# Second graph attention: x loaded in five pieces between the broadcasts, low halves of the next weights on VectorE, sums inverted four at a time

### What is the reference?

```python
def gat_conv(x, src, dst, W, att_src, att_dst, bias, heads, out_ch):
    h = (x @ W).reshape(N, heads, out_ch)
    a_src = jnp.einsum('nhc,hc->nh', h, att_src)
    a_dst = jnp.einsum('nhc,hc->nh', h, att_dst)
    e = jax.nn.leaky_relu(a_src[src] + a_dst[dst], NEG_SLOPE)
    m = jax.ops.segment_max(e, dst, num_segments=N)
    ex = jnp.exp(e - m[dst])
    s = jax.ops.segment_sum(ex, dst, num_segments=N)
    alpha = ex / (s[dst] + 1e-16)
    return jax.ops.segment_sum(h[src] * alpha[:, :, None], dst, num_segments=N).reshape(N, -1) + bias

h = jax.nn.relu(gat_conv(x, src, dst, W1, att_src1, att_dst1, b1, 8, 128))
out = jax.nn.log_softmax(gat_conv(h, src, dst, W2, att_src2, att_dst2, b2, 8, 64), axis=1)
x = _layernorm(x + out)
# then, per layer of the next part: q, k, v = x @ Wq.T, x @ Wk.T, x @ Wv.T and attention over the same edges
```

### What was edited?

`x` is loaded in five pieces of two tiles, each behind the broadcast of parts 3 to 7, and no longer as one load ahead of the broadcast of part 2. `Wk` of the next stage is loaded behind the broadcast of part 8; its casts by ScalarE move from the units from 88 on to those from 120 on. The subtraction that makes its low halves moves from GpSimd to VectorE, after VectorE's last unit. In the second layer the addition ahead of the reciprocal and the reciprocal itself are made for four units at once, every fourth unit, where it was two units, every second one.

```diff
--- before.py
+++ after.py
@@ -853,8 +853,9 @@
     CUT_AT = 56
     A = gat.EARLY
     LATER = PER + H * A
-    NEXT_AT, TOP_AT, EXP_AT, ADD_AT, ROOT_AT = PER + 8, LATER + 11, LATER + 13, LATER + 20, LATER + 27
+    NEXT_AT, TOP_AT, EXP_AT, ADD_AT, ROOT_AT = LATER + 8, LATER + 11, LATER + 13, LATER + 20, LATER + 27
     COLUMNS = 16
+    ROWS_FROM, NEXT_FROM = 3, 8
     KEPT2 = 6
     WIDTH = 2 * (w2.shape[1] // H)
     TAIL = 2 * T // 5
@@ -1009,13 +1010,17 @@
                 sp.dma_start(a_src_rows[i], rows[:]).then_inc(a_stored, 16)
             sp.wait_ge(a_stored, 32)
             load_pair(1, 1)
-            for a, b in row_parts(P):
-                sp.dma_start(gat.y[a:b], x.rearrange("(t p) d -> p t d", p=P)[a:b]).then_inc(rows_loaded, 16)
-            sp.dma_start(next_w[0][:], next_source).then_inc(next_loaded, 16)
             for part in range(2, 2 * H):
                 sp.wait_ge(ramp_done, first_unit(part - 1))
                 load_pair(1, part % H)
-            sp.wait_ge(rows_loaded, 32)
+                i = part - ROWS_FROM
+                if 0 <= i < T // 2:
+                    tiles = slice(2 * i, 2 * i + 2)
+                    for a, b in row_parts(P):
+                        sp.dma_start(gat.y[a:b, tiles], x.rearrange("(t p) d -> p t d", p=P)[a:b, tiles]).then_inc(rows_loaded, 16)
+                if part == NEXT_FROM:
+                    sp.dma_start(next_w[0][:], next_source).then_inc(next_loaded, 16)
+            sp.wait_ge(rows_loaded, 32 * (T // 2))
             sp.wait_ge(logs_stored, 32 * (2 * T - 2))
 
         @block.tensor
@@ -1270,12 +1275,6 @@
                 if n == ROOT_AT:
                     roots_early()
 
-        @block.gpsimd
-        def _(pool):
-            for c in range(NEXT):
-                pool.wait_ge(next_high_done, c + 1)
-                pool.tensor_tensor(next_w[2][:, c], next_w[0][:, c], next_w[1][:, c].bitcast(F32), ALU.subtract).then_inc(next_low_done, 1)
-
         @block.vector
         def _(dve):
             def ramp(u):
@@ -1309,15 +1308,19 @@
                 dve.wait_ge(sum_safe, u + 1)
                 dve.reciprocal(inverse[:, column(u)], sums_safe[:, column(u)]).then_inc(inverted, 1)
 
-            def safe_pair(u):
-                both = slice(u % COLUMNS, u % COLUMNS + 2)
-                dve.wait_ge(exp_done, u + 2)
-                dve.tensor_scalar(sums_safe[:, both], sums[:, both], TINY, None, ALU.add).then_inc(sum_safe, 2)
-
-            def invert_pair(u):
-                both = slice(u % COLUMNS, u % COLUMNS + 2)
-                dve.wait_ge(sum_safe, u + 2)
-                dve.reciprocal(inverse[:, both], sums_safe[:, both]).then_inc(inverted, 2)
+            def safe_four(u):
+                four = slice(u % COLUMNS, u % COLUMNS + 4)
+                dve.wait_ge(exp_done, u + 4)
+                dve.tensor_scalar(sums_safe[:, four], sums[:, four], TINY, None, ALU.add).then_inc(sum_safe, 4)
+
+            def invert_four(u):
+                four = slice(u % COLUMNS, u % COLUMNS + 4)
+                dve.wait_ge(sum_safe, u + 4)
+                dve.reciprocal(inverse[:, four], sums_safe[:, four]).then_inc(inverted, 4)
+
+            def lower_next(c):
+                dve.wait_ge(next_high_done, c + 1)
+                dve.tensor_tensor(next_w[2][:, c], next_w[0][:, c], next_w[1][:, c].bitcast(F32), ALU.subtract).then_inc(next_low_done, 1)
 
             def attend(layer):
                 ramp(layer * PER)
@@ -1328,14 +1331,14 @@
                         ramp(n + 2)
                     if live(0, n - 1) and layer == 0:
                         safe(n - 1)
-                    if live(1, n - 1) and n % 2 == 0:
-                        safe_pair(n - 2)
+                    if live(1, n - 1) and n % 4 == 0:
+                        safe_four(n - 4)
                     if live(layer, n + 1):
                         mask(n + 1)
                     if live(0, n - 1) and layer == 0:
                         invert(n - 1)
-                    if live(1, n - 1) and n % 2 == 0:
-                        invert_pair(n - 2)
+                    if live(1, n - 1) and n % 4 == 0:
+                        invert_four(n - 4)
                     if layer == 0 and CUT_AT <= n < CUT_AT + K:
                         lower_w(n - CUT_AT)
                     if layer == 1:
@@ -1364,7 +1367,7 @@
             def shift_early():
                 dve.wait_ge(max_done, A)
                 dve.wait_ge(logs_done, 1)
-                dve.wait_ge(rows_loaded, 32)
+                dve.wait_ge(rows_loaded, 32 * (T // 2))
                 dve.tensor_tensor(early_shift[:], early_max[:], early_logs[:], ALU.subtract).then_inc(shift_done, 1)
                 dve.wait_ge(shift_done, 1)
 
@@ -1417,6 +1420,8 @@
             dve.wait_ge(dst_done, T)
             dve.tensor_scalar(gap2[:], a_all[:, :, 1], 1.0 - NEG_SLOPE, None, ALU.mult).then_inc(gap_done, 1)
             attend(1)
+            for c in range(NEXT):
+                lower_next(c)
 
 
 class LayerBuffers:
```

### Where does the old version spend its time?

How to read it: one execution, slowest core, us unless ns; L and a number is a source line. 1 busy time by engine, 2 the same in 40 slices (tenths; PEclk the granted TensorE clock), 3 DMA queues, 4 the chain that set the end, 5 groups by cost and what they waited for, 6 DMA issues and landing times. The chain is left out here.

```text
span 1694.2 us, 35474 instructions
## 1 busy us (share of the span) xinstructions
PE 1540.7 (91%) x14602; PEld 1420.0 (84%) x14602; DVE 1263.5 (75%) x2117; ACT 1160.8 (69%) x2089; POOL 53.9 (3%) x67
## 2 busy tenths in 40 slices
PE   6899799999997888788989999998899899999882
PEld 3788799999985777787979999988898899999882
DVE  6996899989467999995437777766832677777577
ACT  3455788888755899897537888883433788888434
POOL 0000000000000100000000100000200000000030
PEclk9999799999997999999999999999899899999995
DMA  5113222300006222212231211104030021000402
GB/s 183 56 55 103 84 71 71 131 31 2 1 0 178 92 93 75 77 34 75 62 126 56 65 55 29 35 5 136 1 121 1 1 83 31 16 14 2 117 13 61
DMA packets 58515, 103.51 MB, mean 61 GB/s; under 512 B 15569, under 2 KB 33713, under 8 KB 58352
## 3 DMA queue, kind: packets, MB, share of 16 engines
q1 hardware_dynamic: 58352, 101.22, 19.3%
HBM read 75.74 MB, written 19.21 MB: 56 GB/s over the span
## 5 line engine op out<-in xcount | busy, mean ns | idle before, releaser
L2112 DVE CUSTOM_DVE_ANT_0 probs_att<-banks,logs_or_y 125x1250 f32<-125x1250 f32 x160 | 227.1, 1457 | 129.9 <-PE banks L2010 129.8
L1028 PE MATMUL banks<-ident,probs_gat 125*125 125x125 f32 x1600 | 215.7, 284 | 43.9 <-ACT probs_gat L1132 43.2
L1028 PEld LDWEIGHTS banks<-ident,probs_gat 125*125 125x125 f32 x1600 | 196.3, 197 | 54.7 <-ACT probs_gat L1132 54.5
L1132 ACT ACTIVATE probs_gat<-probs_gat,neg_max_gat 125x1250 f32<-125x1250 f32 x160 | 214.7, 1342 | 32.6 <-DVE neg_max_gat L1301 32.2
L1301 DVE CUSTOM_DVE_ANT_0 probs_gat<-probs_gat,log_counts 125x1250 f32<-125x1250 f32 x160 | 236.4, 1478 | 0.1
L2069 ACT COPY probs_t_att<-banks 125x500 f32<-125x500 f32 x400 | 200.0, 595 | 40.5 <-PE banks L2029 40.5
L2061 ACT ACTIVATE probs_att<-probs_att,neg_max_att 125x1250 f32<-125x1250 f32 x160 | 215.6, 1371 | 11.9 <-DVE neg_max_att L2112 11.9
L2029 PE MATMUL banks<-ident,probs_att 125*125 125x125 f32 x1600 | 197.7, 279 | 3.3 <-DVE neg_max_att L2112 3.3
L2029 PEld LDWEIGHTS banks<-ident,probs_att 125*125 125x125 f32 x1600 | 182.6, 190 | 16.9 <-issue 16.9
L2038 PE MATMUL banks<-probs_t_att,v_rows 125*64 125x125 f32 x3200 | 189.4, 272 | 5.3 <-ACT probs_t_att L2069 5.3
L1039 PE MATMUL banks<-h,probs_t_gat 125*125 125x128 f32 x1600 | 189.3, 274 | 0.0
(11 more groups left out here) (258 smaller groups left out, 2860.9 us busy)
## 6 DMA issues: line engine op xcount, KB each, us to landing
a_pair<-a_src_rows SPq DMA_DIRECT2D x46, 625.0 KB, 4.9
logs_or_y<-log_rows SPq DMA_DIRECT2D x20, 546.9 KB
w_rows<-in_L_gnn_W_dram SPq DMA_DIRECT2D x12, 512.0 KB, 6.7
log_counts<-counts_fr SPq DMA_DIRECT2D x50, 122.1 KB
x_cols<-feature_cols SPq DMA_DIRECT2D x2, 2500.0 KB
logs_or_y<-x_cols SPq DMA_DIRECT2D x10, 500.0 KB, 5.1
x_rows_sb<-in_x_dram SPq DMA_DIRECT2D x1, 2240.0 KB
x_rows<-x_rows_sb SPq DMA_DIRECT2D x10, 224.0 KB
```

The source lines that it names most:

```text
L1028: block_t = pe.transpose(turned(u)[:, i // 2, (i % 2) * P:(i % 2 + 1) * P], probs[:, u % PROBS, i * P:(i + 1) * P], k.ident[0:P, 0:P])
L1132: act.activation(probs[:, u % PROBS], probs[:, u % PROBS], ACT.Exp, scale=-1.0, bias=neg_max[:, column(u)], accum_out=sums[:, column(u)]). ...
L2112: dve.tensor_tensor_reduce(probs[:, u % SLOTS], scores(u % 2), logs[:, t % KEPT], -1.0, -FLOOR, ALU.add, ALU.min, neg_max[:, column(u)]).t ...
```

### What were the times without the change?

| what | before |
|---|---|
| time, median of 3 | 1696.76 us (1696.71 to 1698.37) |
| profiled execution | 1696.04 us, its span 1694.2 us |
| mean granted TensorE clock | 0.962 |
| busy over the span: PE, DVE, ACT, POOL | 91%, 75%, 69%, 3% |

### What was predicted before the run?

VectorE was taken to set the pace of the second attention (about 522 to 785 us). Savings of 4.8 + 4.3 + 2.9 - 0.75 = 11.2 us took 1696.8 to 1685.6; predicted 1686 us, 1682.5 to 1690.

### Did it help?

Change in run time: -0.71%.

| what | before | after |
|---|---|---|
| time, median of 5 each | 1698.27 us (1696.71 to 1700.70) | 1685.55 us (1684.72 to 1690.52) |
| profiled execution's span | 1694.2 us | 1682.9 us |
| mean granted TensorE clock | 0.962 | 0.964 |

The ratio is 0.9929, 95% interval 0.9915 to 0.9943: faster by 0.7%, 9.7 to 14.4 us.

The account below looks back on a forecast made before the run.

Parts of the forecast that it names:

- The wait for a broadcast: Second attention, third head's ramp: VectorE's 4.83 us wait for its broadcast, queued behind x and next weights, goes; 4.8 us.
- GpSimd's subtractions: Second attention: four masks that meet GpSimd's subtraction take 2.53 us instead of 1.45; moving it saves 4.3 us.
- Fewer small operations: Second attention, VectorE: 20 additions and 20 reciprocals dropped, each worth 0.07 us from start to start; 2.9 us.
- Nothing won by VectorE in the last 20 units: End of second attention: ScalarE is behind and no longer waits, so some 0.75 us of VectorE's saving is lost.
- The added subtractions cost nothing: VectorE's end of second attention: four subtractions, estimated at 0.7 us each, fit where it idles over 10 us.
- The moved casts cost nothing: Second attention: ScalarE's four casts of 0.65 us move to where it waits for masks, 5.6 us in 20; nothing taken.
- The granted clock might shift by a few us: Later stages: the shift might change their granted clock by a few us; named among the likelier smaller misses.

### Why was the prediction right?

It forecast 1686 us (1682.5 to 1690), 11.2 us less than before; 1685.55 us was measured, 12.7 us less by the medians (9.7 to 14.4) and 11.3 between the two profiled executions. **The main cause is that VectorE, which sets the pace of the second attention, lost 11 us from its line: a wait of 4.8 us for a transfer, 4.3 us by which GpSimd had lengthened four masks, and 2 us of small operations by unit 140.** The lead tells it, which is how much earlier the same mask starts than in the kernel before, both counted from the stage's first mask: at unit 140 it is 11.13 us. What happened to the time behind unit 140 is in part the clock's doing, and there the forecast was lucky.

- *The wait for a broadcast, 4.8 us.* Right. The ramp at unit 88 starts with no idle time before it, where it had waited 4.83 us. With the loads alone changed the lead at that unit was 4.82 us, and the kernel took 1690.4 us against 1696.5. What counts is that x and the next weights (2.6 and 1.0 MB) no longer stand ahead of the broadcast: with x in a single load, but behind a later broadcast, the kernel took 1685.7 us and VectorE waited for no transfer. The five pieces earn nothing that was measured.
- *GpSimd's subtractions, 4.3 us.* Right in size, and not only masks suffer. With the subtraction alone moved, no mask took over 1.46 us (2.53 before), the lead was 3.94 us, and the time 1692.0 us against 1696.5. Left on GpSimd but made later, the subtractions lengthened two masks and two ramps. In the kernel before GpSimd's operation begins at 557.96 us and takes 2.23, to 560.19; the mask begins at 558.99 and ends at 561.52, 1.32 us after GpSimd. The Trainium skill, SBUF — State Buffer, section "SBUF: two separate sides", says that a GpSimd operation that reads SBUF and a VectorE operation with two SBUF inputs take a shared pair of ports as an exclusive lock, whichever starts first, and that "the other fully blocks". The trace agrees: the mask ends behind GpSimd by little less than its own undisturbed 1.45 us, as if it had begun only then, and each of the four loses 1.08 us.
- *Fewer small operations, 2.9 us of which 0.75 are lost at the end.* About right. Between units 108 and 136, where nothing else reached VectorE, the lead grows by 0.91 us, 0.0325 us a unit; that is 2.6 us for 80 units, where 2.9 were forecast (the 40 operations at 0.07 us each make 2.8). Tried alone, with the loads left as they were, this can't be told from nothing by the time (ratio 0.9992, 0.9978 to 1.0006); its trace shows a lead of 1.1 us at unit 140, since the broadcast came later in that execution and the wait for it was 0.9 us longer, of which only 0.13 us was time saved ahead of it.
- *Nothing won by VectorE in the last 20 units, 0.75 us lost.* Right in kind. From unit 146 to the last VectorE's lead still grows, from 8.99 to 9.46 us, and ScalarE's stays at 9.0: ScalarE is the later one there, and 0.47 us come to nothing. Between 140 and 146 the fall of the clock hides the rest.
- *The added subtractions cost nothing.* Right. They take 2.47 us, estimated were 2.8, and VectorE idles for 7.7 us behind them.
- *The moved casts cost nothing.* Right in the profiled execution, but not for the reason given, and not shown for every execution. With the casts put back to where they were, and all else changed, the kernel took 1685.4 us, and the lead at unit 140 was 11.16 us for 11.13. The idle time of ScalarE that was counted on, 5.6 us in 20, stands at 700 to 720 us; the casts run from 643 to 681 us, where ScalarE waited 1.8 us in 40 before and not at all after. It worked them off late: the exponential of unit 133 had a lead of 9.8 us, a mask's 10.9, and by unit 136 both were at 11.0. With x in one load, and in the changed kernel's second profiled execution, VectorE waited 0.80 and 0.61 us for TensorE right behind, at unit 134, beside a stretch at half clock that no execution with early casts had there. Whether the casts bring that stretch was not tested.
- *The granted clock might shift by a few us.* It did, more than once, and the parts nearly cancelled, so the total of 11.2 us came out by luck as well as by reasoning. In the profiled executions the stage lost 2.1 us more than the kernel before to a stretch at 0.50 (waits of VectorE for TensorE 3.16 us against 1.06). Behind the stage 0.3 us were lost, 3.6 us won in the second transformer layer, where of these two executions only that of the kernel before ran at 0.50 (from 1316 us on), and 1.2 us given back near the end. Those 3.6 us aren't the change's: the changed kernel's second profiled execution, of 1691.3 us, is at half clock there too, for 10.2 us as the kernel before.

That the clock is behind the 2 us is shown by its place and size, not by a switch that I could throw: in eight executions, one or two of each kernel tried, the waits are 0.7 to 0.9 us with no time at half clock, 1.06 us with 3.4, and 2.85 to 3.47 with 6.8, with the old order of the loads as with the new. So half clock for 6.8 us costs VectorE some 2 to 2.7 us, and for 3.4 us little. Why the clock falls for 6.8 us in one execution and not at all in another stays open. One rival stands untested: all five executions in which VectorE makes the low halves have 6.8 us, the three in which GpSimd makes them 3.4 or none. If that is no chance, the 2 us are a price of the change and not bad luck. The stretches begin close behind an idle time of TensorE of 1.65 us, which ScalarE's table loads make, but the two executions that kept the full clock have that idle time too. The Trainium skill, TensorE: Matmul & The Clock Gate, Part 1, says that the clock is set by how busy TensorE has been recently, at either 1.2 or 2.4 GHz; the traces agree in so far as the granted clock is 0.50 or 1.00 in every stretch of half a us but those in which it changes, and falls behind gaps.

### What carries over to other kernels?

Find the engine that runs without gaps, and count only what leaves its line, by the distance from start to start: here three small terms added up to what the trace had promised. When work moves to another engine or place, read that engine's idle time in the stretch where the work will run, not in another. If the engine waits for a transfer, remove that wait before saving small operations ahead of it: the 0.13 us saved there by the sums alone did not survive it. Before splitting a load, try just moving it behind the transfer that is needed next, and keep GpSimd's operations out of the stretches in which VectorE sets the pace.

### What did the runs show of the hardware?

GpSimd's four subtractions of 128x512, recorded as 8.6 us of GpSimd's time in all, cost VectorE 4.3 us, though neither engine waits for the other by a semaphore. What VectorE loses follows from where GpSimd's operation ends: in the twelve meetings of three traces (the kernel before, the loads alone changed, the sums alone changed) VectorE's operation ended 1.32 us behind it. So a ramp that began 0.55 us ahead of that end lost only 0.36 us (1.87 us for 1.51), and masks that began 1.21 us ahead of it lost 1.08. And executions of one unchanged kernel differ by more than a small term: the changed kernel took 1684.7 to 1691.3 us, the kernel before 1692.3 to 1701.7, and in the traces that were compared much of the difference sits in few stretches at half clock. A term of 1 to 2 us is read from the leads, not from the times.
